# Routed experts of a state-space and mixture-of-experts block: second layer partly in fp16 halves, weights read by TensorE at register addresses

**Profile.** How to read it: one execution, slowest core, us unless ns; L and a number is a source line. 1 busy time by engine, 2 the same in 40 slices (tenths; PEclk the granted TensorE clock), 3 DMA queues, 4 the chain that set the end, 5 groups by cost and what they waited for, 6 DMA issues and landing times.

```text
span 193.9 us, 5147 instructions
## 1 busy us (share of the span) xinstructions
PE 161.9 (83%) x1357; PEld 123.5 (64%) x1357; DVE 133.0 (69%) x578; ACT 116.9 (60%) x311; POOL 114.1 (59%) x165
## 2 busy tenths in 40 slices
PE   0540788673998999999959999999999999999892
PEld 0420676552754545444428999999999999984351
DVE  2999979999948555975127777777768758620275
ACT  3156234864245778966624788888888888765200
POOL 1725376675585777877710367777777877774000
PEclk9999999999589999999996999999999999999999
DMA  6946993022233354433212222222232222000865
GB/s 187 338 178 186 277 396 114 14 47 54 43 81 85 96 101 94 110 97 98 68 53 57 60 70 75 71 77 68 69 83 57 74 72 69 16 30 18 258 224 158
DMA packets 28168, 20.96 MB, mean 108 GB/s; under 512 B 12126, under 2 KB 23658, under 8 KB 28154
## 3 DMA queue, kind: packets, MB, share of 16 engines
q1 hardware_dynamic: 25440, 15.80, 29.1%
q0 software_dynamic: 2272, 4.24, 7.2%
q10 hardware_dynamic: 442, 0.76, 1.2%
HBM read 12.80 MB, written 6.34 MB: 99 GB/s over the span
## 4 chain that ended last, share of the span: by engine, by line
PE 39%; SPq 18%; POOL 13%; DVE 12%; issue 8%; DMA 8%; POOLq 0%; DVEq 0%; ACT 0%
SPq L314 17%; PE psY L1218 10%; PE psG L1218 9%; POOL expert_rows L416 7%; DMA w_raw<-expert_results 3%; PE psU L1205 2%; PE psU L1204 2%; PE psU L1203 2%; POOL gd L388 2%; DVE stats L678 2%; DMA fst<-in_first 1%; POOL rstd L394 1%; PE psT L1203 1%; DMA expert_rows<-rows,pos 1%; PE psT L1189 1%
## 5 line engine op out<-in xcount | busy, mean ns | idle before, releaser
L461 POOL DMA_INDIRECT expert_results<-results,to_row x39 | 39.1, 1003 | 20.4 <-issue 9.1
L416 POOL DMA_INDIRECT expert_rows<-rows,pos x32 | 31.7, 992 | 9.6 <-issue 9.3
L541 ACT ACTIVATE hs<-psU,par 128x512 f32<-128x512 f32 x32 | 21.9, 686 | 12.3 <-PE psU L1100 12.2
L613 ACT ACTIVATE hs<-psU,b_now 128x128 f32<-128x128 f32 x80 | 22.9, 369 | 8.9 <-PE psU L1205 6.5
L970 DVE COPY gs<-w1hl 128x1024 f16 x39 | 17.3, 444 | 10.9 <-issue 10.9
L1218 PE MATMUL psY<-gd,hs 128*128 128x128 f32 x160 | 22.2, 282 | 0.0
L1112 PE MATMUL psY<-hs,w_raw 128*128 128x512 f32 x42 | 22.0, 614 | 0.0
L1218 PE MATMUL psG<-gd,hs 128*128 128x128 f32 x152 | 21.1, 282 | 0.0
L1218 PEld LDWEIGHTS psY<-gd,hs 128*128 128x128 f32 x160 | 19.4, 192 | 0.0
L1218 PEld LDWEIGHTS psG<-gd,hs 128*128 128x128 f32 x152 | 18.5, 192 | 0.0
L1049 PE MATMUL psV<-h1T,par 128*128 128x256 f32 x16 | 8.1, 599 | 11.7 <-DVE psU L777 10.9
(11 more groups left out here) (239 smaller groups left out, 466.8 us busy)
## 6 DMA issues: line engine op xcount, KB each, us to landing
w_raw<-in_w SPq DMA_DIRECT2D x20, 256.0 KB, 6.1
xg<-expert_rows SPq DMA_DIRECT2D x39, 65.0 KB, 1.8
x_sb<-in_x SPq DMA_DIRECT2D x4, 256.0 KB, 4.8
mtab<-modulation SPq DMA_DIRECT2D x8, 128.0 KB, 3.2
w_raw<-expert_results SPq DMA_DIRECT2D x4, 256.0 KB, 6.0
w_raw<-expert_results SPq DMA_DIRECT2D x2, 512.0 KB, 5.6
expert_results<-results,to_row POOLq DMA_INDIRECT x39, 2.2
expert_rows<-empty SPq DMA_DIRECT2D x9, 65.0 KB, 1.9
```

Of the source, the lines that this page charges most:

```text
L416: g.indirect_dma_start(rows_dram, bass.IndirectOffsetOnAxis(ap=pos[:, n:n + 1], axis=0), rows[:, n // TOPK, n % TOPK, 0:ROW], None).then_i ...
L461: g.indirect_dma_start(back_dram, bass.IndirectOffsetOnAxis(ap=to_row[:, n:n + 1], axis=0), yg[:, n, :], None, bounds_check=T * TOPK - 1, ...
L541: s.activation(hs[:, u % 4, :], hidden_of(u)[:], ACT.Gelu, bias=p_("b1")[:, r:r + 1], scale=1.0 / WSCALE).then_inc(act_done, 1)
L613: last = s.activation(hs[:, n, ch * P:ch * P + P], routedU[n][:, ch * P:ch * P + P], ACT.Gelu, bias=b1_now[:, n, ch:ch + 1], scale=1.0 / W ...
```

**Timings so far.**

- time, median of 3 runs: 194.59 us (194.57 to 195.54)
- the profiled execution: 195.78 us, span 193.9 us
- TensorE matmuls busy: 161.9 us (83%)
- VectorE busy: 133.0 us (69%)
- ScalarE busy: 116.9 us (60%)
- GpSimd busy: 114.1 us (59%)
- mean granted TensorE clock: 0.974 of full speed

**Task.**

```python
h = _layernorm(x) * (1 + ca) + sa
x = x + ga * _L0_attn_ref(h, ...)              # scan over 256 steps, 128 states
h = _layernorm(x) * (1 + cb) + sb
return x + gb * _L0_ffn_ref(h, ...)

def _L0_ffn_ref(x, rW, rb, W1, b1, W2, b2, sW1, sb1, sW2, sb2):
    shared = (_gelu(xf @ sW1 + sb1) @ sW2 + sb2).mean over the 2 shared experts
    gates = xf @ rW + rb                       # 8 experts
    topk_vals, topk_idx = jax.lax.top_k(gates, 2)
    w = softmax(topk_vals) placed at topk_idx
    y = _gelu(xf @ W1 + b1) @ W2 + b2          # each expert: 128 -> 512 -> 128
    return shared + sum over experts of w * y
```

**Change tried.**

1. Of the four 128-row chunks of each routed second layer, three are computed in fp16 halves. Their weights are split once, ahead of the routed stage, for all eight experts (scaled by 64 on ScalarE, high and low halves by VectorE). Their GELU output stays in PSUM; VectorE writes its high half and then its low half for each tile. The three fp32 products become nine fp16 products. The fourth chunk stays in fp32.
2. The copies of weights into fixed buffers go. TensorE loads six expert numbers into registers at the head of each turn of four tiles, and reads the first-layer weights, the second-layer weights and the second bias at addresses computed from them.
3. The first-layer bias of every tile is found once, by four matmuls with a one-hot matrix, and copied for each tile.
4. The fetched rows of all tiles stay in a buffer of their own (over the space of the rows sent out); weights are read from there by ScalarE, and the row numbers are copied by VectorE instead of GpSimd.
5. The routing weights carry the factor 1/64.

```diff
 TensorE, head of the routed stage:
+            def experts_from(t):
+                return load(mybir.EngineType.PE, expert_i[0:1, bass.ds(t, UNROLL + 2)], UNROLL + 2, NE - 1)
+
+            pe.wait_ge(wlo_done, 2 * NE)
             turn_rows(0, 0)
             shared_back(len(JOBS) - 2)
-            tile_steps(pe, routed)
+            pe.wait_ge(tiles_done, 1)
+            pe.wait_ge(b1_done, 1)
+            pe.wait_ge(b2_done, 1)
+            tile_steps(pe, routed, experts_from)
...
 TensorE, turn_rows:
-                    last = tr(routedT[n % 2][:, P * half:P * half + P], xg[:].bitcast(F16)[:, n, D * half:D * half + D], ident16[:])
+                    last = tr(routedT[n % 2][:, P * half:P * half + P], xg.bitcast(F16)[:, bass.ds(t + k, 1), D * half:D * half + D], ident16[:])
...
 TensorE, first_layer:
-                pe.wait_ge(r_first, t + (k + 1))
...
+                    pe.wait_ge(r_split, t + (k + 1 - UNROLL))
                 for ch in range(HC):
                     o = routedU[n][:, ch * P:ch * P + P]
-                    high, low = w1_now[:, n % 2, ch * P:ch * P + P], w1_now[:, n % 2, H + ch * P:H + ch * P + P]
+                    high, low = (w1hl[:, bass.ds(e, 1), at + ch * P:at + ch * P + P] for at in (0, H))
                     mm(o, high, xgT[:, n, 0, :], start=True, stop=False)
                     mm(o, high, xgT[:, n, 1, :], start=False, stop=False)
                     last = mm(o, low, xgT[:, n, 0, :], start=False, stop=True)
...
 TensorE, second_layer:
-                pe.wait_ge(r_second, t + (k + 1))
+                pe.wait_ge(r_split, t + (k + 1))
...
-                mm(o, unscale16[:], b2_now[:, n, :], start=True, stop=False)
-                for ch in range(HC):
+                mm(o, ones16[:], b2s[:, bass.ds(e * D, D)], start=True, stop=False)
+                for ch in range(SPLIT, HC):
                     c128 = slice(ch * P, ch * P + P)
-                    last = mm(o, hs[:, n, c128], w2_now[:, n % 2, c128], start=False, stop=ch == HC - 1)
+                    mm(o, hs[:, n, c128], w2_raw[:, bass.ds(e + NS, 1), c128], start=False, stop=False)
+                for ch in range(SPLIT):
+                    c128 = slice(ch * P, ch * P + P)
+                    high, low = (w2hl[:, bass.ds(e + NS, 1), at + ch * P:at + ch * P + P] for at in (0, H))
+                    mm(o, hs_h[:, n, c128], high, start=False, stop=False)
+                    mm(o, hs_h[:, n, c128], low, start=False, stop=False)
+                    last = mm(o, hs_l[:, n, c128], high, start=False, stop=ch == SPLIT - 1)
...
 VectorE, routed stage:
-                v.tensor_copy(tags[:, bass.ds(t + k, 1), :], xg[:, n, NUMBER:WEIGHT + 1]).then_inc(r_num, 1)
-            def take_first(t, k, e):
...
-                v.tensor_copy(w1_now[:, n % 2, :], w1hl[:, bass.ds(e, 1), :]).then_inc(r_first, 1)
...
-                v.tensor_copy(b1_now[:, n, :], p_("b1")[:, bass.ds(e * HC + NS * HC, HC)]).then_inc(r_bias, 1)
-            def take_second(t, k, e):
...
-                v.tensor_copy(b2_now[:, n, :], b2s[:, bass.ds(e * D, D)])
-                v.tensor_copy(w2_now[:, n % 2, :], w2_raw[:, bass.ds(e + NS, 1), :]).then_inc(r_second, 1)
+            def take_bias(t, k):
...
+                v.tensor_copy(b1_now[:, n, :], b1_all[:, bass.ds(t + k, 1), :]).then_inc(r_bias, 1)
+            def take_number(t, k):
...
+                v.tensor_copy(to_row[:, n:n + 1], xg[:, bass.ds(t + k, 1), NUMBER]).then_inc(r_row, 1)
+            def split(t, k):
+                n = k % UNROLL
+                dve.wait_ge(r_act, t + (k + 1))
+                if from_tile(t, k, UNROLL):
+                    dve.wait_ge(r_down, t + (k + 1 - UNROLL))
+                seen = routedU[n][:, 0:SPLIT_H]
+                v.tensor_copy(hs_h[:, n, :], seen).then_inc(r_high, 1)
+                dve.wait_ge(r_high, t + (k + 1))
+                tt(hs_l[:, n, :], seen, hs_h[:, n, :], ALU.subtract).then_inc(r_split, 1)
...
                 if inside(t, k + 1):
-                    take_first(t, k + 1, experts[k + 2])
+                    take_bias(t, k + 1)
                     copy_turned(t, k + 1)
...
                 if inside(t, k - 1):
-                    take_second(t, k - 1, experts[k])
+                    split(t, k - 1)
+                if inside(t, k - 2):
+                    take_number(t, k - 2)
...
 ScalarE, routed stage:
-                for ch in range(HC):
-                    last = s.activation(hs[:, n, ch * P:ch * P + P], routedU[n][:, ch * P:ch * P + P], ACT.Gelu,
-                                        bias=b1_now[:, n, ch:ch + 1], scale=1.0 / WSCALE)
+                for ch in range(HC - 1, -1, -1):
+                    hid = slice(ch * P, ch * P + P)
+                    to = routedU[n][:, hid] if ch < SPLIT else hs[:, n, hid]
+                    last = s.activation(to, routedU[n][:, hid], ACT.Gelu, bias=b1_now[:, n, ch:ch + 1], scale=1.0 / WSCALE)
...
 ahead of the routed stage, ScalarE (eight times) and VectorE (eight times):
+            def second_shown(e):
+                act.wait_ge(s_w[NS + e], 32)
+                act.wait_ge(wlo_done, NE + e - 1)
+                s.activation(shown[e % 2][:, 0:SPLIT_H], w2_raw[:, NS + e, 0:SPLIT_H], ACT.Copy, scale=WSCALE)
+                s.activation(w2_raw[:, NS + e, SPLIT_H:], w2_raw[:, NS + e, SPLIT_H:], ACT.Copy, scale=WSCALE).then_inc(whi_done, 1)
...
+            def second_halves(e):
...
+                seen = shown[e % 2][:, 0:SPLIT_H]
+                step(v.tensor_copy(w2hl[:, NS + e, 0:SPLIT_H], seen))
+                tt(w2hl[:, NS + e, H:H + SPLIT_H], seen, w2hl[:, NS + e, 0:SPLIT_H], ALU.subtract).then_inc(wlo_done, 1)
...
 TensorE, once, between two units of the shared experts:
+            def find_biases():
+                pe.wait_ge(chosen_done, 1)
+                pe.wait_ge(s_b1, 16)
+                pe.wait_ge(slot_done, PARTS)
+                for ch in range(HC):
+                    last = mm(psV[:, P + ENTRIES * ch:P + ENTRIES * ch + ENTRIES], b1_rows[:, ch * P:ch * P + P], chosen[:], start=True, stop=True)
+                last.then_inc(b1_found, 1)
```

More of the change, by code:

```diff
@@ L52 @@
 UNROLL = 4
+SPLIT = 3
+SPLIT_H = SPLIT * P
 TILES = T * TOPK // P + NE - 1
@@ L63 @@
 BIAS_AT = 20
+FIND_AT = 20
 SECOND_BANK_FROM = 9
@@ L95, with program @@
 CONST, N_CONST = columns(("ident", P), ("lower", P), ("row", TOPK * NT), ("region", NE),
-                         ("expert", NE), ("k128", NT), ("j128", ENTRIES), ("j", ENTRIES))
-def program(nc, x, first, wmod, params, consts, rb, w1, w2, b2, lowrow, out):
+                         ("expert", NE), ("k128", NT), ("j128", ENTRIES), ("j", ENTRIES), ("p", 1))
+def program(nc, x, first, wmod, params, consts, rb, w1, w2, b1r, b2, lowrow, out):
     rows_dram = nc.dram_tensor("expert_rows", [NE * RG + P, ROW], I32, kind="Internal").ap()
@@ L116, in program @@
         rw_h, rw_l, rb_h, rb_l = sb("rw_h", [P, NE], F16), sb("rw_l", [P, NE], F16), sb("rb_h", [P, NE], F16), sb("rb_l", [P, NE], F16)
-        empty, unscale16 = sb("empty", [P, ROW], I32), sb("unscale16", [P, P], F16)
+        empty = sb("empty", [P, ROW], I32)
         half_pow = sb("half_pow", [P, 2 + NT])
@@ L140, in program @@
         hT32 = sb("hT32", [P, 2, SEQ])
-        rows = sb("rows", [P, NT, TOPK, ROW_PITCH], I32)
-        halves = rows[:].bitcast(F16)
+        rows_xg = sb("rows_xg", [P, max(NT * TOPK * ROW_PITCH, ENTRIES * ROW)], I32)
+        rows = rows_xg[:, 0:NT * TOPK * ROW_PITCH].rearrange("p (i k r) -> p i k r", i=NT, k=TOPK)
+        xg = rows_xg[:, 0:ENTRIES * ROW].rearrange("p (n r) -> p n r", n=ENTRIES)
+        halves = rows_xg[:].bitcast(F16)[:, 0:2 * NT * TOPK * ROW_PITCH].rearrange("p (i k r) -> p i k r", i=NT, k=TOPK)
         h2T = sb("h2T", [P, 2, T], F16)
@@ L149, in program @@
         cnt, tl, tl_k, tl_sum, ones8 = sb("cnt", [P, NE]), sb("tl", [P, NE]), sb("tl_k", [P, NE, NT]), sb("tl_sum", [P, NE]), sb("ones8", [P, NE])
-        jump, past, past_j = sb("jump", [1, NE]), sb("past", [1, ENTRIES, NE]), sb("past_j", [1, ENTRIES, NE])
-        tile_f, tile_i = sb("tile_f", [1, 2, ENTRIES]), sb("tile_i", [1, ENTRIES], I32)
+        jump, past, past_j = sb("jump", [1, NE]), sb("past", [NE, ENTRIES, NE]), sb("past_j", [1, ENTRIES, NE])
+        tile_f, tile_i = sb("tile_f", [NE, 2, ENTRIES]), sb("tile_i", [1, ENTRIES], I32)
         expert_i = sb("expert_i", [1, ENTRIES + 2], I32)
+        chosen, b1_rows, b1_all = sb("chosen", [NE, ENTRIES]), sb("b1_rows", [NE, H]), sb("b1_all", [P, ENTRIES, HC])
         end_f, end_i = sb("end_f", [1, NE]), sb("end_i", [1, NE], I32)
@@ L156, in program @@
         sh = sb("sh", [P, GT, D])
-        xg, xgT = sb("xg", [P, UNROLL, ROW], I32), sb("xgT", [P, UNROLL, 2, P], F16)
-        tags, to_row = sb("tags", [P, ENTRIES, 2], I32), sb("to_row", [P, UNROLL], I32)
+        xgT, to_row = sb("xgT", [P, UNROLL, 2, P], F16), sb("to_row", [P, UNROLL], I32)
         yg = results
```

(148 more changed lines are left out.)

5 lines of the change are left out of this document (1 added, 4 removed).

**Predicted.** The prediction took TensorE to bound the routed stage; -8 us for fp16 products and +5 us for register loads sum to -3 us, so 191.6 us, with a range of 186 to 201.5 us.

**Outcome.** Slower: a run takes 23.3% more time than it did.

The changed kernel takes 242.37 us (median of 4 runs, 239.46 to 245.01) against 194.91 us. The ratio compares the faster executions of each kernel alone, 241.20 and 239.46 us here, and is 1.233 (95% interval 1.223 to 1.243): 45 us slower. The profiled execution took 241.2 us, with a span of 239.4 us.

What follows compares the result with a forecast made beforehand.

Steps and rivals of the forecast that it cites:

- the fp16 products: TensorE, routed stage: three fp32 products (0.705 us) become nine fp16 (0.50 us), about 0.20 us less a tile, 8 us over 39.
- loading the expert numbers into registers: TensorE, routed loop: eleven loads, at most 11 us; queued matmuls should cover about half, leaving 5 us.
- the address arithmetic: TensorE, ahead of some 25 matmuls a tile: slows issue by 0.1 us a tile (4 us), counted only on the slower side.
- worst case: Routed stage: register loads not covered at all (11 us) plus address arithmetic (4 us), less 8 us, gives 201.5 us.
- VectorE and ScalarE fit under 1.6 us a tile: Routed stage: VectorE about 1.5 us a tile with two passes and smaller copies, ScalarE about 1.45 us; both under 1.6.
- The preparation of the split weights: Ahead of the routed stage: it should fit there; no cost in the sum.

**Why the prediction was wrong.**

The prediction was 191.6 us (186 to 201.5): 8 us off for the fp16 products, 5 us on for loading the expert numbers into registers. The kernel takes 242.37 us. Two terms on the cost side failed, the address arithmetic above all.

**Main cause.** TensorE's sequencer, not its array, sets the pace of the routed stage. The change puts eighteen address instructions into each tile, one in front of every matmul whose register address is new. A matmul of 128 columns needs only 0.056 us of the array; once issue sets the pace, an address instruction costs 0.07 to 0.12 us, measured by the turn of four tiles as their number changes. With all eighteen a turn takes 12.43 us; with the first layer's eight left out 8.61 us; with four a tile left, but 23 matmuls still reading register addresses, 7.35 to 7.59 us and 198.08 us in all; with TensorE's operands at fixed addresses and nothing loaded, all else in place, 6.47 us and 190.18 us. So register addresses and loads together cost some 50 us, and the rest of the change gives back 3 to 5. Of the 5.96 us that a turn loses between 6.47 and 12.43, 1.41 is idle time of TensorE at the head of the turn, and the rest is the slower tiles, 1.14 us each (2.76 against 1.62).

**The step that failed** is the price of the address arithmetic. The prediction left it out of the sum and gave it 0.1 us a tile (4 us) in its worst case only, a figure that it took from no row. Measured, it is about 0.1 us an instruction, and the eighteen add 1.14 us to a tile. The trace of the kernel before held a warning. VectorE's copies at register addresses, each with an address instruction in front, start and duration in us:

```profile
117.90 0.16 DVE L964 COPY tags<-xg 128x2 int32 x1
117.99 0.20 DVE L979 COPY b_now<-b2s 128x128 f16 x1
118.12 0.43 DVE L980 COPY gd<-w_raw 128x512 f32 x1
```

Their starts lie 0.09 and 0.13 us apart. That was harmless among copies of 0.16 to 0.43 us, and shows only that an address can be had in about a tenth of a microsecond; but eighteen tenths exceed the 1.6 us that a tile was to take on TensorE. The prediction judged the cost against the engine it came from, not against matmuls of 0.056 us.

**The load of the expert numbers.** The forecast was 11 loads of 1 us, about half of it covered by queued matmuls, 5 us. (There are ten loads: one ahead of the loop, eight in it, one behind.) With the load and a single register address a turn took 7.14 to 7.20 us instead of 6.47, some 5 us over the eight turns, so for a TensorE that keeps up the size was right. In the changed kernel the cover failed: TensorE stood idle for 12.3 us in all at nine heads of turns, about a quarter of what the register addresses and loads cost. That is a second miss, and it hangs on the first: the same load left 2.8 us of idle time in all with one address instruction a tile, 10.2 with ten and 11.5 with sixteen. That nothing is queued any more when the load begins is the likely reason. The Trainium skill, TensorE: Matmul & The Clock Gate, in its opening table, gives the engine a queue of 64 instructions. The run with one address, idle for at most 0.6 us at a head, agrees with a queue that still holds work when the load begins, and the changed kernel, with up to 1.5, with one that has run empty; no run here measures its depth.

**The gain of the fp16 products.** Forecast 0.20 us a tile, 8 us. With all operands at fixed addresses a tile took 1.62 us against 1.78: 0.17 us, 6.5 us for 39 tiles. The fp32 product that stays is what was mis-sized: alone between fp16 products it takes 0.28 us (from 121.41 to 121.69 in that run's timeline), not the 0.235 of one in a row of four.

```profile
121.41 0.44 PE L1255 MATMUL psY<-w_raw,hs 128*128 128x128 f32 x2
121.69 0.22 PE L1259 MATMUL psY<-w_raw,gs 128*128 128x128 f16 x1
```

In all, the run with fixed addresses was 0.985 times the kernel before (interval 0.968 to 1.002), so the gain is clear in the turn and not quite in the total.

**What held.** VectorE and ScalarE fit under 1.6 us a tile, as forecast: with fixed addresses they were busy 6.02 and 5.59 us of a turn of 6.47. The preparation of the split weights did not visibly delay the routed stage: its first GELU began at 103.42 us, against 103.76 before, and that point lay anywhere from 101.44 to 105.98 us in variants that differ in the routed stage alone.

**Not the clock.** The granted clock fell to 0.936 on average from 0.974; in the loop it fell behind idle heads of turns. It cost the loop nothing: turns with a mean clock of 0.86 and of 1.00 both took 12.43 us.

**What to carry to other kernels.**

Price a register address by the instruction that computes it, on the engine that issues it, against the time of the operation behind it: beside a copy of 0.4 us it did not show, in front of every matmul of 0.056 us it takes the lead. Count the distinct addresses in the compiled program, not the matmuls; one address that serves many matmuls is cheap. And read a TensorE that may be bound by issue by the distance between starts and by whether the period follows the granted clock, for its busy time stays high (10.54 of 12.43 us) and its waits show little (12.3 us in all). Its weight loads told more plainly: busy for 7.09 of 7.14 us before, for 7.81 of 12.43 after.

**What was not expected of the hardware.**

- Instruction issue can be hidden behind the array up to a point: with nine address instructions a tile two of four tiles took 1.73 and 1.62 us, where 1.62 is the pace with none, while with eighteen each tile of a turn at the full clock took 2.72 us or more. The loss is not proportional to the number.
- Time lost to a lower clock came back. In the changed kernel a tile at a granted clock of 0.50 (1.2 GHz) took 3.41 us and the next, at 1.00, only 2.21 (starts at 185.54, 188.95 and 191.16 us): 5.62 for the two, against 5.61 for a pair at the full clock (148.24 to 153.85). This fits an issue that runs ahead while the array is slow.
- In the second layer of the changed kernel matmuls start 0.055 us apart in spite of the address instructions among them (155.84, 155.89). Perhaps the fp32 product in front of them gives the issue time to run ahead; no run tests that. The delay shows mainly in the first layer and around the head of a tile, not where all of its causes are.
